# One encoder layer with eight experts: who makes the two halves of each expert's weights

**Profiler page.** One profiled execution on the slowest core, in us unless ns is written; L12 is line 12 of the kernel. 1 busy time (PEld: TensorE's weight loads), 2 busy tenths in 40 slices (PEclk: granted clock), 3 DMA queues, 4 the chain that ended last, 5 costly groups with the idle time before them and its releaser, 6 DMA issues. The chain is left out here.

```text
span 2833.1 us, 52941 instructions
## 1 busy us (share of the span) xinstructions
PE 2348.1 (83%) x15478; PEld 1515.8 (54%) x15478; DVE 2002.5 (71%) x3197; ACT 1471.9 (52%) x2410; POOL 1337.8 (47%) x994
## 2 busy tenths in 40 slices
PE   4889889889889874788998898899886388988886
PEld 2445556556556553444555565565555255555554
DVE  4873876876876863794578768777776377777776
ACT  3454555555656552355455565565554255555553
POOL 0341744744754663143347546546646244444442
PEclk9999999999999996998999999999998699999998
DMA  3000000000010013200000100100102423232320
GB/s 87 23 30 1 8 16 16 15 30 15 15 30 15 15 31 83 67 23 16 8 1 16 30 15 15 30 15 15 30 22 56 109 83 85 80 87 70 82 79 19
DMA packets 89508, 104.76 MB, mean 37 GB/s; under 512 B 30797, under 2 KB 66902, under 8 KB 89388
## 3 DMA queue, kind: packets, MB, share of 16 engines
q1 hardware_dynamic: 73836, 72.81, 9.1%
q0 software_dynamic: 13376, 30.34, 3.9%
q10 hardware_dynamic: 2176, 0.01, 0.0%
HBM read 62.28 MB, written 45.21 MB: 38 GB/s over the span
## 5 line engine op out<-in xcount | busy, mean ns | idle before, releaser
L929 POOL TENSOR_TENSOR arena<-arena 128x512 f32 (+1 forms) x512 | 798.5, 1595 | 172.4 <-ACT arena L1001 162.1
L667 PE MATMUL ps<-arena 128*128 (+5 forms) x2112 | 730.8, 346 | 68.4 <-DVE arena L1526 40.3
L668 PE MATMUL ps<-arena 128*128 (+5 forms) x2112 | 728.5, 345 | 0.0
L669 PE MATMUL ps<-arena 128*128 (+5 forms) x2112 | 726.9, 344 | 0.0
L1108 PE MATMUL ps<-arena 128*128 (+1 forms) x2048 | 576.7, 282 | 178.5 <-DVE arena L1012 177.0
L1012 DVE SCALAR_TENSOR_TENSOR arena<-arena 128x512 f16<-128x512 f16 (+1 forms) x512 | 477.1, 934 | 319.7 <-ACT arena L968 220.5
L1017 DVE TENSOR_TENSOR arena<-arena 128x512 f32<-128x512 f32 x512 | 535.0, 1045 | 62.3 <-ACT arena L976 53.1
L1109 PE MATMUL ps<-arena 128*128 (+1 forms) x2048 | 576.6, 282 | 0.0
L1110 PE MATMUL ps<-arena 128*128 (+1 forms) x2048 | 575.9, 281 | 0.0
L976 ACT ACTIVATE arena<-ps 128x512 f32 (+1 forms) x512 | 302.8, 591 | 404.4 <-DVE arena L1012 303.9
L968 ACT ACTIVATE arena<-arena 128x512 f16 (+1 forms) x512 | 322.6, 630 | 193.1 <-PE ps L1110 106.1
(11 more groups left out here) (231 smaller groups left out, 2523.5 us busy)
## 6 DMA issues: line engine op xcount, KB each, us to landing
arena<-in_L_ffn_w SPq DMA_DIRECT2D x18, 1024.0 KB, 11.4
token_rows<-arena SPq DMA_DIRECT2D x16, 1026.0 KB
arena<-in_xT SPq DMA_DIRECT2D x18, 512.0 KB, 4.6
residual_rows<-arena SPq DMA_DIRECT2D x16, 512.0 KB, 2.9
arena<-residual_rows SPq DMA_DIRECT2D x16, 512.0 KB, 4.4
out_tokens<-arena SPq DMA_DIRECT2D x16, 512.0 KB
arena<-token_rows,arena POOLq DMA_INDIRECT x88, 4.0
out_tokens<-arena POOLq DMA_INDIRECT x88, 2.6
```

The source lines that it names most:

```text
L667: nc.tensor.matmul(out, x_hi, y_hi, start=start and i == 0, stop=False)
L668: nc.tensor.matmul(out, x_hi, y_lo, start=False, stop=False)
L669: last = nc.tensor.matmul(out, x_lo, y_hi, start=False, stop=stop and i == len(parts) - 1)
L929: pool.tensor_tensor(x, x, g.m[:], ALU.subtract).then_inc(s.sub, 1)
```

**Starting point.**

| what | value |
|---|---|
| time, median of three | 2835.55 us |
| span of the profiled execution (its own time was not recorded apart) | 2833.1 us |
| TensorE busy, whole span | 2348.1 us (83%) |
| VectorE busy, whole span | 2002.5 us (71%) |
| ScalarE busy, whole span | 1471.9 us (52%) |
| GpSimd busy, whole span | 1337.8 us (47%) |
| 2434 to 2506 us, one expert's worth: TensorE, VectorE, ScalarE, GpSimd busy | 62.70, 53.68, 40.32, 32.74 us |

**Reference program.**

```python
# T = 8194 tokens, D = 256, E = 8 experts, F = 1024; C = 1281 rows per expert
idx = argmax(softmax(x @ gate_w + gate_b)); prb = probability of idx
pos = rank of the token among those of its expert; kept = pos < C
buf[idx, pos] = x
hmid = relu(einsum('ecd,edf->ecf', buf, w1) + b1)
ybuf = einsum('ecf,efd->ecd', hmid, w2) + b2
y = nan_to_num(ybuf[idx, pos] * (prb * kept))
h = h + y
```

**Modification.** In the second group ScalarE makes the high halves straight from the raw weights, with the scale in the same instruction, in four pieces of 1024 columns (two of w1, two of w2) at steps 4 to 7, and no longer writes the scaled weights back over the raw ones. VectorE makes each low half from raw weight, scale and high half in one instruction, in the same four pieces, at steps 6 and 7 of the second group and 0 and 1 of the third. GpSimd's two subtractions go.

```diff
@@ -1332,6 +1332,14 @@
         q = ep * PAIR + i // NG
         return None if isinstance(q, int) and q == E - 1 else q
 
+    def piece(half, n):
+
+        which, part = n // 2, n % 2
+        raw, hi, lo = ((g.w1_raw, g.w1_hi, g.w1_lo), (g.w2_raw, g.w2_hi, g.w2_lo))[which]
+        chunks = (DC, FC)[which] // 2
+        at = slice(part * chunks, (part + 1) * chunks)
+        return raw[:, at], hi[:, half, at], lo[:, half, at], which
+
     def rounds(engine, group):
 
         group(0, 0)
@@ -1376,12 +1384,6 @@
                                                                                           axis=0),
                                             in_=g.res[:, i % 2, t], in_offset=None, bounds_check=T - 1,
                                             oob_is_err=False).then_inc(s.put[i % 2], 16)
-
-            def low(q, half, which):
-                pool.wait_ge(s.w_high, q * 2 + which + 1)
-                settle(g, pool)
-                raw, hi, lo = ((g.w1_raw, g.w1_hi, g.w1_lo), (g.w2_raw, g.w2_hi, g.w2_lo))[which]
-                pool.tensor_tensor(lo[:, half], raw[:], hi[:, half], ALU.subtract).then_inc(s.w_low, 1)
 
             def group(ep, i):
                 q = prepared(ep, i)
@@ -1399,11 +1401,7 @@
                     settle(g, pool)
                     if later(ep, i, 2):
                         gather(*later(ep, i, 2))
-                    if prepare:
-                        low(q, 1 - half, 0)
                     scatter(*before)
-                    if prepare:
-                        low(q, 1 - half, 1)
 
             rounds(pool, group)
             pool.wait_ge(s.y_done, ROUNDS * PG)
@@ -1438,23 +1436,12 @@
                     wait(act, s.l2, n - 2)
                     nc.scalar.activation(g.hh[:, k, 0:w], g.hf[:, k, 0:w], ACT.Copy).then_inc(s.h_high, 1)
                     q = prepared(ep, i)
-
-                    step = (i % NG - 1) * FC + f - 4
-                    if 0 <= step < 8 and q is not None:
-                        which, part = step // 4, step % 2
-                        raw, hi = ((g.w1_raw, g.w1_hi), (g.w2_raw, g.w2_hi))[which]
-                        chunks = (DC, FC)[which] // 2
-                        at = slice(part * chunks, (part + 1) * chunks)
-                        if step % 4 < 2:
+                    if i % NG == 1 and f >= 4 and q is not None:
+                        raw, hi, _, which = piece(1 - half, f - 4)
+                        if f == 4:
                             act.wait_ge(s.w_sc, q + 1)
-                            nc.scalar.activation(raw[:, at], raw[:, at], ACT.Copy,
-                                                 scale=g.f_sc[:, 1 - half, which:which + 1])
-                        else:
-                            if part == 0:
-                                act.drain()
-                            nc.scalar.activation(hi[:, 1 - half, at], raw[:, at], ACT.Copy)
-                        if step % 4 == 3:
-                            act.drain().then_inc(s.w_high, 1)
+                        nc.scalar.activation(hi, raw, ACT.Copy, scale=g.f_sc[:, 1 - half, which:which + 1])\
+                            .then_inc(s.w_high, 1)
 
             for c in range(DC):
                 high(0, 0, c)
@@ -1539,6 +1526,14 @@
                         dve.wait_ge(s.w_red, q + 1)
                         expert_scales(nc, g, dve, 1 - half)
                         dve.drain().then_inc(s.w_sc, 1)
+                    if q is not None and (i % NG, f) in ((1, 6), (1, 7), (2, 0), (2, 1)):
+                        m = (f - 6) % FC
+                        raw, hi, lo, which = piece(1 - half, m)
+                        dve.wait_ge(s.w_high, q * 4 + m + 1)
+                        made = v.scalar_tensor_tensor(out=lo, in0=raw, scalar=g.f_sc[:, 1 - half, which:which + 1],
+                                                      in1=hi, op0=ALU.mult, op1=ALU.subtract)
+                        if m % 2:
+                            made.then_inc(s.w_low, 1)
 
             for c in range(DC):
                 low(0, 0, c)
```

**Predicted.** No engine was taken as full; a loop of results, gathers and scatters, weight load and maximum sets the pace. Per expert 7.2 us saved less 2.2 charged gives 5.0, times seven 35 us: 2800 us, range 2781 to 2817.

**Outcome.** Faster: a run takes 1.8% less time than it did.

The kernel with the change takes 2786.21 us (median of four runs, 2785.19 to 2787.72) against 2836.91 us before (2835.28 to 2840.24): a ratio of 0.9824, with a 95% interval of 0.9810 to 0.9838, or 50.7 us less. The profiled execution took 2786.97 us, its span is 2785.2 us. Busy time of VectorE hardly moved (2002.5 to 1994.5 us), GpSimd's fell from 1337.8 to 1284.4 us, ScalarE's from 1471.9 to 1444.5 us.

What follows compares the result with a forecast made beforehand.

Steps and rivals of the forecast that it cites:

- The main cause: Third group: GpSimd's two 4.2 us subtractions stretch the VectorE subtraction beside each to 3.66 and 4.63 us, against 0.56 alone.
- No engine full, TensorE starving while the results are scattered and the next weights loaded: Inside an expert, a loop sets the pace: results end 2528.4 us, scatters land, load issues 2542.2, maximum starts 2551.8; TensorE starves.
- The load is tied to the scatters, not to the low halves: SyncE's next weight load: issued only once the scatters have landed; signalling low halves earlier does not by itself advance it.
- 7.2 us per expert for the two holds: Third group, ahead of the results' end: both stretched VectorE subtractions lie on the loop, 3.1 + 4.1 us saved per expert.
- 2.2 us per expert for VectorE's pieces on the loop: Four added 1024-column pieces cost 4.7 us per expert; two fall where VectorE has little slack, so 2.2 us are charged.
- The rest of the cycle unchanged: Outside the third group: the sum counts no gain there, only 7.2 us freed less 2.2 us charged per expert.
- ScalarE's lighter load hidden: ScalarE loses half of its weight steps, which are mostly hidden; the sum gives them no gain.
- The forecast gain of 5.0 us per expert: Whole sum: 7.2 us freed less 2.2 us charged, for each of seven prepared experts, 35 us.

**Why the prediction was right, and where its sum was not.**

Forecast were 2800 us in a range of 2781 to 2817; 2786.21 us were measured, 50.7 us less than before where 35 were forecast.

**The main cause.** Forecast was that GpSimd's two subtractions per expert hold up VectorE's subtraction of the hidden rows beside them. That is shown, and it is the main cause of the gain. With the two GpSimd subtractions left out of the kernel before and all else kept, it took 2784.36 us, 64.46 us per expert; with such subtractions put back beside the new kernel, on scratch that nobody waits for, 2837.29 us and 72.33 us per expert, against 64.97 in the new kernel and 72.87 before. The held instruction took 3.54 us where it takes 0.56 alone, and ended 0.42 us after GpSimd's. The Trainium skill, SBUF — State Buffer, section on the two separate sides of SBUF, has it that VectorE and GpSimd share a port pair which the one that starts first holds for a whole instruction, and that a VectorE instruction with two SBUF inputs meets this only against a GpSimd instruction that reads SBUF. The runs agree on three counts: the instruction with two SBUF inputs was held, the one with a PSUM input took its usual 0.56 us beside the same GpSimd subtraction, and a GpSimd memset of 3.53 us, which reads nothing, held up nothing (2790.79 us, 64.60 us per expert). On who comes first they differ by a little, as told in the last section.

**No engine full, TensorE starving while the results are scattered and the next weights loaded.** Forecast was that a loop sets the pace: results of the middle group finished, gather, scatter, weights of a later expert loaded, their maximum taken. This step missed in part. From the finished results to the load TensorE was busy 13.48 of 13.94 us before, so it did not starve there. It starved where VectorE was held: it was busy 18.38 of the 23.57 us from the third group to the finished results, and 17.38 of 17.45 us in the new kernel. So the hold cost time because TensorE lacked the low halves of the hidden rows, and with the hold gone TensorE is the full engine of that stretch. The load does lie on the chain of work that ended last, for four experts in either kernel, and for the others the chain runs through the engines; no run changed the load alone, so how much of the pace is the loop's stays open.

**The load is tied to the scatters, not to the low halves.** Right. It went out 13.1 us after the results were finished, as it had 13.85 us before, and the maximum still waits for it, 23.3 us in six waits against 22.8. Making the low half earlier bought nothing by itself: with the early signals of the new kernel but GpSimd subtractions beside, the time was the old one.

**7.2 us per expert for the two holds.** Nearly right: the stretch from the third group's first subtraction to the finished results fell from 23.57 to 16.85 us, by 6.7 us, when only the GpSimd subtractions were left out.

**2.2 us per expert for VectorE's pieces on the loop.** This term of the sum failed. A piece takes 1.28 us, close to the 1.2 forecast, but the four together cost almost nothing: without them the kernel took 2785.72 us against 2786.21, and the stretch of the third group was 17.23 us against 17.45, 0.2 us. I charged two of them by how busy VectorE is at the start of the third group. But TensorE is busy for nearly the whole stretch with them and without (17.38 of 17.45 and 17.23 of 17.23 us), and VectorE has waits that the pieces fill: without them it waits 26.6 us longer for ScalarE's high halves, over seven experts.

**The rest of the cycle unchanged.** Missed as well: 1.8 us of the 7.9 us per expert lie outside the third group. From the maximum to the third group it takes 24.74 us against 25.83, from finished results to the load 13.41 against 13.94, and on to the next maximum 9.37 against 9.53. The first of these has a cause in the traces: GpSimd's reduction over the partitions, which VectorE needs for the scale factors, comes late. Wherever a GpSimd subtraction has run since the last such reduction, the reduction waits about 6 us for its issue, and VectorE waits for it. These are waits of the kernel before, from the first prepared expert to the end (who waited for whom, total, times, longest), and one reduction with VectorE's wait behind it (timeline):

```profile
POOL arena L1394 <- issue: 37.3, 6, 7.1
DVE arena L1210 <- POOL arena L1394: 9.6, 6, 3.0
```

```profile
2419.97 0.38 POOL L1394 PARTITION_ALL_REDUCE arena<-arena  x1 [5.87 <-issue]
2420.39 0.16 DVE L1210 SCALAR_TENSOR_TENSOR arena<-arena 128x1 f32<-128x1 f32 x1 [2.74 <-POOL arena L1394]
```

In the new kernel the reduction follows the scatter at once (timeline), and VectorE does not wait for it in any expert:

```profile
2471.13 0.98 POOL L1383 DMA_INDIRECT out_tokens<-arena  x1 [0.30 <-issue]
2472.13 0.51 POOL L1396 PARTITION_ALL_REDUCE arena<-arena  x1
```

In the kernel before, the stretch took 24.49 and 24.80 us in the two experts where VectorE waited 0.28 us for the reduction, and 25.84, 26.95 and 27.09 us where it waited 1.65, 2.74 and 1.68 us. With the subtractions on scratch beside the new kernel the wait was 6.0 us in six and the stretch 25.33 us; in the kernels that run no GpSimd subtraction before the last group there is no such wait, and it is 24.2 to 24.7 us. TensorE's granted clock over this stretch is 0.92 of 2.4 GHz before and after, so it does not explain the difference. No run changed the reduction alone, so its price, about 1 us per expert by these rows, is read from the traces; the other 0.7 us stay open.

**ScalarE's lighter load hidden.** Right: with four more ScalarE copies of 1024 columns per expert in the new kernel, where the old one had its last four weight steps, the cycle was 64.67 us, no longer than the 64.97 of the new kernel.

**What was not forecast at all.** GpSimd's first IOTA comes at 11.13 us instead of 2.25, behind 9.17 us of issue, and the first load of the image goes out 6.6 us later. The IOTA was early in the two kernels whose experts have GpSimd subtractions and late in the five whose experts have none, and one small subtraction in the last group, where GpSimd idles, brought it back to 2.25 us and the time to 2781.53 us. So by the two profiles the change gained 55.5 us from the first prepared maximum on and lost 7.6 us ahead of it, 47.9 us net; the one added subtraction gave 4.7 us of that back. I read this as GpSimd keeping from one execution to the next the code that it used last, which no run shows directly. The Trainium skill, GPSIMD Engine Reference, section Instruction dispatch, states that the first call to freshly loaded GpSimd code costs about 6 us with no instruction of its own in the profile. The 7.13 us of issue ahead of that last subtraction, and 7.33 us ahead of one of the old ones, are near that size; whether they are such a loading of code no run shows.

**Luck in the number.** The forecast gain of 5.0 us per expert fell short of the measured 7.9, and the late start that nobody forecast took some of the difference back. Without its 7.6 us the time would have been about 2779 us (an estimate from the two profiles), just below the range of 2781 to 2817; the new kernel with the small subtraction at its end, which starts early, took 2781.53 us.

**What to carry to other kernels.**

Ask of every elementwise GpSimd instruction that reads SBUF which VectorE instructions with two SBUF inputs run beside it: one that starts during it is held until GpSimd is done, so work moved to GpSimd "for free" is paid on VectorE, here 6.7 us per expert for 8 us of GpSimd work, where the same work on VectorE itself cost 0.2 us. Look also at the GpSimd instructions that follow: behind the subtractions the reduction waited 6 us for its issue. Find the full engine of a stretch before charging added work to it: VectorE work that fits into its waits while TensorE is full costs nothing. And compare the first microseconds of two programs as well: a change at the end can move them.

**What the runs showed of the hardware that was not expected.**

A VectorE subtraction that began 0.12 us ahead of GpSimd's by the records (2522.49 against 2522.61 us) was held for it all the same, 4.63 us. With a longer lead it is the other way round: in the kernel before, a VectorE instruction with two SBUF inputs began 0.62 us ahead of GpSimd's subtraction (2441.06 against 2441.68 us) and took its usual 1.22 us, while the subtraction took 4.53 us instead of 4.08. A GpSimd reduction waited about 6 us for its issue where a subtraction had run since the last reduction, and not at all where none had. And a single GpSimd subtraction near the end of the program moved its first IOTA from 11.13 to 2.25 us; I take it that some state of GpSimd outlives an execution.
